# A two-FFN attention block: new instruction orders on all engines

**Trace summary.** One profiled execution on the slowest core, in us unless ns is written; L12 is line 12 of the kernel. 1 busy time (PEld: TensorE's weight loads), 2 busy tenths in 40 slices (PEclk: granted clock), 3 DMA queues, 4 the chain that ended last, 5 costly groups with the idle time before them and its releaser, 6 DMA issues.

```text
span 801.4 us, 11231 instructions
## 1 busy us (share of the span) xinstructions
PE 687.1 (86%) x4022; PEld 553.9 (69%) x4022; DVE 465.2 (58%) x1631; ACT 391.3 (49%) x667; POOL 83.2 (10%) x113
## 2 busy tenths in 40 slices
PE   2999999999998889998884590096899999999997
PEld 2899768876787666875553250043699999999997
DVE  4122227498888888998986978823343433342421
ACT  1554658785486745685524450001343453543542
POOL 2237200120010300003100200000000000000000
PEclk9999999999999989999857696597899999999999
DMA  6120010000100001000000010000100200200000
GB/s 191 46 70 6 1 40 14 1 1 0 54 1 1 1 1 40 1 1 0 1 27 0 14 40 0 0 0 1 40 1 1 54 1 1 53 1 1 14 1 14
DMA packets 17766, 14.76 MB, mean 18 GB/s; under 512 B 1384, under 2 KB 14384, under 8 KB 17712
## 3 DMA queue, kind: packets, MB, share of 16 engines
q1 hardware_dynamic: 17712, 14.05, 6.0%
HBM read 9.86 MB, written 4.19 MB: 18 GB/s over the span
## 4 chain that ended last, share of the span: by engine, by line
PE 41%; DVE 13%; issue 1%; ACT 1%; POOL 0%; DVEq 0%
PE y_ps L1080 16%; PE h_ps L1067 4%; PE h_ps L1035 4%; PE h_ps L1037 4%; PE h_ps L1036 4%; DVE pr L1826 2%; DVE pr L1828 1%; DVE X L1829 1%; DVE cb L1827 1%; DVE G L1817 1%; PE m_ps L1249 1%; DVE prod L1815 1%; PE m_ps L1221 1%; PE m_ps L1230 1%; PE m_ps L1067 1%
## 5 line engine op out<-in xcount | busy, mean ns | idle before, releaser
L1080 PEld LDWEIGHTS y_ps<-w,hb 128*128 128x128 f32 x2048 | 268.3, 194 | 29.2 <-ACT hb L578 4.7
L1080 PE MATMUL y_ps<-w,hb 128*128 128x128 f32 x2048 | 270.9, 277 | 5.8 <-DVE acc L1621 3.1
L578 ACT ACTIVATE hb<-h_ps,cols 128x512 f32<-128x512 f32 x256 | 170.3, 686 | 168.5 <-PE h_ps L1037 167.8
L1621 DVE SCALAR_TENSOR_TENSOR acc<-y_ps,comb,acc 128x128 f32<-128x128 f32 x240 | 67.4, 344 | 120.9 <-PE y_ps L1080 119.8
L1035 PE MATMUL h_ps<-xh,w1h 128*128 128x512 f32 x256 | 126.1, 492 | 0.1
L1037 PE MATMUL h_ps<-xl,w1h 128*128 128x512 f32 x256 | 103.6, 405 | 0.0
L1036 PE MATMUL h_ps<-xh,w1l 128*128 128x512 f32 x256 | 103.3, 403 | 0.0
L547 ACT ACT_TABLE_LOAD x58 | 74.4, 1283 | 1.8 <-PEq L2221 0.8
L1037 PEld LDWEIGHTS h_ps<-xl,w1h 128*128 128x128 f32 x256 | 49.6, 194 | 11.9
L1035 PEld LDWEIGHTS h_ps<-xh,w1h 128*128 128x128 f32 x256 | 50.4, 197 | 7.7 <-ACT hb L578 3.6
L1036 PEld LDWEIGHTS h_ps<-xh,w1l 128*128 128x128 f32 x256 | 50.6, 198 | 1.4 <-issue 0.5
(11 more groups left out here) (308 smaller groups left out, 903.0 us busy)
## 6 DMA issues: line engine op xcount, KB each, us to landing
w1s<-in_w SPq DMA_DIRECT2D x8, 256.0 KB, 2.7
gated<-zt SPq DMA_DIRECT2D x4, 512.0 KB, 3.5
gk<-gated SPq DMA_DIRECT2D x4, 512.0 KB, 4.6
xin<-in_x SPq DMA_DIRECT2D x4, 256.0 KB, 3.1
residual<-rs SPq DMA_DIRECT2D x4, 256.0 KB, 2.3
rs<-residual SPq DMA_DIRECT2D x4, 256.0 KB, 4.8
out_x<-xr SPq DMA_DIRECT2D x4, 256.0 KB, 2.4
win<-in_win SPq DMA_DIRECT2D x1, 400.0 KB, 3.4
```

The lines of the kernel that those rows point to most:

```text
L578: nc.scalar.activation(hb[:, q % HBUF, :], hbank(n, q)[:], ACT.Gelu, bias=col("b1", q)).then_inc(gelu_done, 1)
L1080: ins = nc.tensor.matmul(yps[e % YBANKS][:, b * D:(b + 1) * D], hb[:, q % HBUF, b * P:(b + 1) * P], w2[:, e, hc, :], start=(hc == 0 and b ...
L1621: ins = V.scalar_tensor_tensor(dst[:, b, :], yps[e % YBANKS][:, b * D:(b + 1) * D], comb[:, b, e:e + 1], acc[:, b, :], ALU.mult, ALU.add)
```

**Starting point.**

| | before |
|---|---|
| median of 3 executions | 797.91 us (792.69 to 798.76) |
| profiled execution, its own time | 803.21 us |
| its span in the profile | 801.4 us |
| TensorE busy | 687.1 us (86%) |
| VectorE busy | 465.2 us (58%) |
| ScalarE busy | 391.3 us (49%) |
| GpSimd busy | 83.2 us (10%) |

**Reference program.**

```python
x = x + 0.5 * ffn(layernorm(x))     # 8 experts, 128 -> 512 -> 128, exact gelu, top-2 combine
x = x + attn(layernorm(x))          # in-projection, conv + silu, gates, a recurrence, group norm
x = x + 0.5 * ffn(layernorm(x))     # the same weights

# the recurrence inside attn, per batch and head (16 heads of 16 channels), along 512 tokens
def step(S, inp):
    ct, st, kt, vt, bt = inp
    Sd = stack([ct * S[0] + st * S[1], -st * S[0] + ct * S[1]])
    pred = einsum('bhsd,bhd->bhs', Sd, kt)
    Sn = Sd + bt * (vt - pred)[..., None] * kt
    return Sn, Sn
retrieved = einsum('blhsd,blhd->blhs', Y, Q) * sel_C_gate
y = groupnorm(retrieved @ readout_w)   # statistics over all 512 tokens of a batch
```

**Change tried.** The bodies of the functions are unchanged. The order of the calls is another on TensorE, VectorE, ScalarE and GpSimd, and PLAN with it. On all engines FFN chunks move against attention work. The part behind the last scan, in full, and a few of the other moves:

```diff
 # TensorE
             lanes_of(3, "qt", qs, qs_ready, 8)
+            lanes_of(3, "xm", xk, xk_ready, 8)
             out_of(2, 0)
-            lanes_of(3, "xm", xk, xk_ready, 8)
+            out_of(2, 1)
             pe.wait_ge(ret_ready, 3)
             nc.tensor.transpose(job("retT", 3)[:, 0:P], ret[:].rearrange("p 5 3 -> p (5 3)"), ident).then_inc(m_full, 1)
-            out_of(2, 1)
-            out_of(3, 0)
-            out_of(3, 1)
             warm_scan(4)
             pe.wait_ge(r_ready, 4)
             nc.tensor.transpose(job("rT", 4)[:, 0:P], rL[:].rearrange("p 6 i -> p (6 i)"), ident).then_inc(m_full, 1)
+            out_of(3, 0)
+            out_of(3, 1)
             pe.wait_ge(ret_ready, 4)
             nc.tensor.transpose(job("retT", 4)[:, 0:P], ret[:].rearrange("p 6 4 -> p (6 4)"), ident).then_inc(m_full, 1)
 # VectorE
             segment(3, 6)
             att_read(3, 0)
-            out_back(2)
             segment(3, 7)
             att_read(3, 1)
+            out_back(2)
             out_turn(3)
             out_back(3)
...
             segment(2, 0)
             segment(2, 1)
+            out_back(1)
             segment(2, 2)
-            out_back(1)
             segment(2, 3)
             segment(2, 4)
+            att_norms(3)
             segment(2, 5)
+            att_rates(3)
             segment(2, 6)
-            att_norms(3)
-            att_rates(3)
             att_decay(3)
 # ScalarE
...
-            starts(2, 1)
             decays(2)
             drive(2)
+            doubled(2, gk, gk_ready)
             turned(2, "q", qTt)
             turned(2, "k", kTt)
-            doubled(2, gk, gk_ready)
+            starts(2, 1)
+            lanes_g(3)
             turning(2)
-            doubled(2, xk, xk_ready)
             dots_out(2, 0)
-            lanes_g(3)
             dots_out(2, 1)
 # GpSimd
             sums(1)
+            x_scale(3)
             keys(1)
-            x_scale(3)
             scaled(1, bp, gk, gk_ready, bp_ready)
+            scaled(1, tail, xk, xk_ready, dec_ready)
             a_scale(2)
             sums(2)
-            scaled(1, tail, xk, xk_ready, dec_ready)
             keys(2)
...
```

More of the change, by code:

```diff
@@ L764, in _ @@
             router(0)
+            for q in range(0, 3):
+                chunk(0, q)
             weights_T(-2)
-            for q in range(0, 13):
+            for q in range(3, 27):
                 chunk(0, q)
             turned_x(-2)
-            for q in range(13, 32):
+            for q in range(27, 32):
                 chunk(0, q)
-            chunk(1, 0)
+            for q in range(0, 4):
+                chunk(1, q)
             table(LOGEXP)
             router(1)
-            for q in range(1, 7):
-                chunk(1, q)
             xnorm(-1)
-            weights_T(-1)
             keys(-1, 0)
@@ L781, in _ @@
             keys(-1, 3)
-            for q in range(7, 9):
+            chunk(1, 4)
+            branch_in(-1)
+            weights_T(-1)
+            for q in range(5, 8):
                 chunk(1, q)
-            branch_in(-1)
             table(SILU)
@@ L787, in _ @@
             gate(-1)
-            chunk(1, 9)
+            queries(-1, 0)
+            chunk(1, 8)
+            queries(-1, 1)
+            for q in range(9, 11):
+                chunk(1, q)
             gates(-1)
[L790 to L793, removed]
             table(LOGEXP)
             norms(-1)
[L796 to L799, removed]
+            for q in range(11, 17):
                 chunk(1, q)
             turned(-1, "q", qTt)
-            turned(-1, "k", kTt)
-            turned_x(-1)
-            for q in range(22, 24):
+            chunk(1, 17)
+            magnitude(-1)
+            for q in range(18, 20):
                 chunk(1, q)
             decays(-1)
-            for q in range(24, 26):
+            chunk(1, 20)
+            turned(-1, "k", kTt)
+            for q in range(21, 25):
                 chunk(1, q)
-            drive(-1)
-            for q in range(26, 31):
+            doubled(-1, xk, xk_ready)
+            for q in range(25, 27):
                 chunk(1, q)
             turning(-1)
+            drive(-1)
+            turned_x(-1)
+            doubled(-1, gk, gk_ready)
+            chunk(1, 27)
+            dots_out(-1, 0)
+            dots_out(-1, 1)
+            for q in range(28, 31):
+                chunk(1, q)
+            lanes(0)
             chunk(1, 31)
-            dots_out(-1, 0)
             table(LOGEXP)
             router(2)
-            doubled(-1, gk, gk_ready)
-            doubled(-1, xk, xk_ready)
             lanes_g(0)
@@ L821, in _ @@
                 chunk(2, q)
-            dots_out(-1, 1)
-            lanes(0)
-            xnorm(0)
[L825 to L832, removed]
+            weights_T(0)
+            chunk(2, 3)
+            lanes_x(0)
+            for q in range(4, 7):
+                chunk(2, q)
+            xnorm(0)
+            for q in range(7, 9):
                 chunk(2, q)
@@ L835, in _ @@
             keys(0, 1)
+            chunk(2, 9)
             keys(0, 2)
             keys(0, 3)
+            for q in range(10, 13):
+                chunk(2, q)
+            branch_in(0)
             table(SILU)
@@ L840, in _ @@
             gate(0)
-            chunk(2, 10)
             starts(0, 0)
+            lanes_q(0)
+            for q in range(13, 15):
+                chunk(2, q)
             gates(0)
[L844 to L847, removed]
+            chunk(2, 15)
+            starts(0, 1)
             queries(0, 0)
+            chunk(2, 16)
             queries(0, 1)
-            for q in range(14, 16):
+            for q in range(17, 19):
                 chunk(2, q)
@@ L853, in _ @@
             norms(0)
-            starts(0, 1)
-            for q in range(16, 20):
+            for q in range(19, 23):
                 chunk(2, q)
             turned(0, "q", qTt)
-            for q in range(20, 22):
+            chunk(2, 23)
+            turned(0, "k", kTt)
+            chunk(2, 24)
+            magnitude(0)
+            chunk(2, 25)
+            turned_x(0)
+            for q in range(26, 29):
                 chunk(2, q)
[L860 to L863, removed]
+            decays(0)
+            chunk(2, 29)
+            dots_out(0, 0)
+            for q in range(30, 32):
                 chunk(2, q)
-            turned_x(0)
-            chunk(2, 27)
-            decays(0)
+            doubled(0, gk, gk_ready)
+            turning(0)
             drive(0)
[L869 to L873, removed]
+            lanes_g(1)
             table(LOGEXP)
             router(3)
-            lanes_g(1)
-            for q in range(1, 3):
+            for q in range(0, 3):
                 chunk(3, q)
-            dots_out(0, 0)
+            dots_out(0, 1)
             chunk(3, 3)
-            dots_out(0, 1)
+            doubled(0, xk, xk_ready)
+            lanes(1)
             chunk(3, 4)
-            lanes(1)
+            lanes_x(1)
+            weights_T(1)
             chunk(3, 5)
[L885 to L889, removed]
             xnorm(1)
-            branch_in(1)
-            for q in range(8, 10):
+            for q in range(6, 9):
                 chunk(3, q)
-            table(SILU)
-            conv(1)
-            gate(1)
             keys(1, 0)
@@ L900, in _ @@
             keys(1, 3)
-            chunk(3, 10)
+            branch_in(1)
+            chunk(3, 9)
+            table(SILU)
+            conv(1)
+            gate(1)
+            for q in range(10, 12):
+                chunk(3, q)
             lanes_q(1)
+            chunk(3, 12)
             starts(1, 0)
-            chunk(3, 11)
             queries(1, 0)
-            chunk(3, 12)
             queries(1, 1)
+            for q in range(13, 15):
+                chunk(3, q)
             gates(1)
@@ L910, in _ @@
             norms(1)
-            for q in range(13, 15):
-                chunk(3, q)
[L913 to L920, removed]
+            chunk(3, 15)
+            turned(1, "q", qTt)
+            chunk(3, 16)
+            magnitude(1)
+            for q in range(17, 21):
+                chunk(3, q)
+            decays(1)
             for q in range(21, 24):
                 chunk(3, q)
-            decays(1)
-            for q in range(24, 26):
+            starts(1, 1)
+            drive(1)
+            chunk(3, 24)
+            turned(1, "k", kTt)
+            for q in range(25, 28):
                 chunk(3, q)
+            out_of(1, 0)
+            chunk(3, 28)
+            turning(1)
             dots_out(1, 0)
-            for q in range(26, 28):
+            for q in range(29, 32):
                 chunk(3, q)
-            drive(1)
-            for q in range(28, 32):
-                chunk(3, q)
-            turning(1)
             dots_out(1, 1)
@@ L937, in _ @@
             doubled(1, xk, xk_ready)
+            out_of(1, 1)
             lanes_x(2)
             xnorm(2)
-            out_of(1, 0)
```

(345 more changed lines are left out.)

109 lines of the change are left out of this document (47 added, 62 removed), and 47 rows, old and new, of the table PLAN.

**Effect.** Run time went down by 4.6%.

| | before | after |
|---|---|---|
| median | 795.6 us (792.69 to 798.76) | 759.41 us (757.05 to 760.9) |
| ratio, 95% interval | | 0.9542 (0.949 to 0.9594) |
| span of the profiled execution | 801.4 us | 757.5 us |
| TensorE busy | 687.1 us | 681.1 us |
| VectorE busy | 465.2 us | 458.6 us |

A forecast was written before the change was run, and what follows sets the result against it. TensorE was taken to bound both FFN passes and VectorE the stretch between; 797.9 us less 18 for the hole behind the last scan and 3 for the other moves gave 777 us, range 766 to 787.

The forecast's parts named there:

- The hole behind the last scan: Behind the last scan: VectorE's 19.77 us wait for transposed rL closes when dummies and transpose go first; net about 18 us.
- The price set against it: Between the two transposes behind the last scan: readout products placed there give back an estimated 1 to 2 us.
- No gain in the second FFN: In both FFN passes TensorE is all but full, so reordering inside them can win little.
- New waits will come with them, and I count 3 us: VectorE-bound stretch: the other moves take some of 15.7 us of waits, new waits come, 3 us gained.
- The slower outcome: Tiles before the hole: in-order queues lose over 18 us to new waits, about 800 us; no separate chance given.
- the dummies fall behind the scan: Last scan: a partial loss, dummies lagging the scan steps at a low clock, some 788 us; no separate chance given.

**Why the prediction was right about the hole and wrong about the other moves.**

The forecast was 777 us (766 to 787); measured were 759.4 us, 36.2 us under before instead of 18 to 21.

**The hole behind the last scan: right.** The forecast said that TensorE stood 37 us before two readout products whose input VectorE wrote late, that 56 dummy products were stuck behind them, and that VectorE therefore waited 19.8 us for the next transpose; moving the dummies and the transpose ahead would save some 18 us. With that move alone the kernel took 781.8 us, 16.7 us less, and its profile ended 19.8 us earlier. VectorE's wait fell to 0.22 us. The price set against it, 1 to 2 us for readout products between the two transposes, came as a wait of 2.24 us in the changed kernel, 1.8 us more than before. It goes with TensorE's clock: with this move alone the products ran at a granted clock of 1.00 instead of 0.54 and took 2.02 us instead of 3.64, and the wait was 0.69 us. This move is the largest single cause of the gain, 16.7 of 36.2 us.

**No gain in the second FFN: right.** It takes 229 us in both profiles. In the first tile of the first FFN, where TensorE's second chunk started some 4 us earlier with the new order alone, the medians show no gain either (ratio 1.0008, 0.9983 to 1.0033).

**"New waits will come with them, and I count 3 us": wrong, and it is the step that failed.** That was the term for all other moves. They brought 18.9 us: 9.4 us by the orders up to the attention of tile 2, put alone into the kernel before, and 9.5 us by those between the third and the last scan, put in beside the move behind the last scan. That move and these two add to 35.6 us, or 4.4% of the time by their ratios; the whole change brought 36.2 us, or 4.6%. Two things were wrong in the step.

First, the waits. From 140 to 540 us VectorE's waits sum to 33 us; the forecast weighed the three largest, 15.7 us. Between the third and the last scan VectorE had long waits of 11.0 us, of which the forecast named one, 5.2 us, and discounted it against new waits. With the new orders there, 1.6 us were left, so hardly a new one came. VectorE's order and that of its partners both count: with TensorE, ScalarE and GpSimd in the new order and VectorE in the old one among the steps of the third scan, the kernel took 777.4 us, against 772.3 us with both and 781.8 us with neither, and a new wait of 6.8 us stood there. VectorE's new order alone was not run.

Second, the busy time. The forecast took VectorE's busy time as given and looked at waits alone. But 17.5 us of it, from 80 us to the last scan, was time in which GpSimd held it: instructions of 0.2 us that lasted up to 2 us because a GpSimd product ran. The new orders let them meet less: 10.6 us. Most of the difference lies ahead of the third scan, and the orders up to the attention of tile 2 bring it alone: 12.6 us became 7.0. Of this fall, 5.2 us lie between the first scan and the third, where VectorE is busy for 183 of 207 us and the stretch became 7.1 us shorter. That the hold lies on the path is shown by adding it to the changed kernel: with 22 unused GpSimd products VectorE's instructions became 12.9 us longer and the kernel 13.1 us slower by the medians (10 us by the ratios to the kernel before). How the 9.4 us of these orders divide between less hold, shorter waits and earlier work is read from the traces and was not tried apart.

**The slower outcome** that the forecast named, new waits of the in-order queues at about 800 us, did not come; nor did the dummies fall behind the scan (788 us): VectorE waits 0.22 us for the transpose behind them, and the last scan with the read-out up to that transpose takes 44 us instead of 63.

**What to carry to other kernels.**

Read an engine's busy time as well as its waits: where two engines share a resource, compare each instruction's longest duration with its median, and look at what ran beside the long ones. In a stretch that one engine fills, count every wait of that engine as a gain that another order may take, and look for filler work placed behind a blocked instruction in an in-order queue, since it comes due later on the path. Spread the next tile's preparation among the steps of a long scan, and change the orders of its partner engines with it.

**What the runs showed of the hardware.**

VectorE and GpSimd hold each other up in both directions. In the changed kernel a GpSimd sum that takes 1.27 us alone took 3.03 us, beside a VectorE product that kept its 1.85 us; the VectorE product that began before the sum was through took 2.83 us (1.86 us elsewhere). TENSOR_REDUCE on VectorE was not touched: with 22 GpSimd products added to the changed kernel, the three that ran beside these kept their usual duration, while products of VectorE with two inputs went from about 0.2 to as much as 1.1 us. The Trainium skill, "SBUF — State Buffer", section "Who interferes with whom", says the same of that instruction on trn2.

The 16 readout products between the transposes took 3.64 us in the changed kernel and 2.02 us in the kernel before with only the order behind the last scan changed. The granted clock of TensorE was 0.54 and 1.00 of full speed there: most of the first stretch ran at the 1.2 GHz level, all of the second at 2.4 GHz, though the dummy products ahead had run in the same rhythm, 48 in 26.9 us and 8 in about 5.5 us, in both. What made the clock fall in one of them was not tried.
